# A decoder on one core: rounded queries and keys stored once each, and sixteen experts computed by three products of rounded parts

**Profile.** The page is one execution under the profiler, slowest core; times in us unless marked ns, Lnnn a source line. Parts: engine busy times, 40 slices in busy tenths (PEclk is TensorE's granted clock), DMA queues, the critical chain, the costliest instruction groups (busy, mean ns, idle before and its releaser), DMA issues. The chain is left out here.

```text
span 2019.7 us, 26665 instructions
## 1 busy us (share of the span) xinstructions
PE 1537.0 (76%) x9178; PEld 983.1 (49%) x9178; DVE 1154.1 (57%) x2219; ACT 875.4 (43%) x1114; POOL 266.1 (13%) x293
## 2 busy tenths in 40 slices
PE   7936888637888856999267539999860599999993
PEld 4622333212333525888133213333440599999993
DVE  3637888538887123111286547777112577777774
ACT  2202777313777321111243205666421466666661
POOL 0010000010000002444000010000006022212221
PEclk9976999876999687999678658999765799999997
DMA  7553331153331053775500142321033777777763
GB/s 233 217 181 64 74 70 33 43 139 58 64 64 33 14 208 107 178 190 140 136 0 31 63 93 49 62 50 33 6 131 123 211 218 214 210 214 202 215 184 94
DMA packets 197365, 234.79 MB, mean 116 GB/s; under 512 B 27154, under 2 KB 143508, under 8 KB 197268
## 3 DMA queue, kind: packets, MB, share of 16 engines
q1 hardware_dynamic: 180900, 212.83, 37.1%
q0 software_dynamic: 14304, 18.65, 5.5%
q10 hardware_dynamic: 2064, 2.10, 0.3%
HBM read 169.11 MB, written 64.01 MB: 115 GB/s over the span
## 5 line engine op out<-in xcount | busy, mean ns | idle before, releaser
L1906 PE MATMUL mx_ps<-mx_x_hi,mx_up_hi 128*128 128x256 f32 x736 | 206.7, 281 | 12.0 <-DVE mx_x_lo L2005 12.0
L1906 PE MATMUL mx_ps<-mx_x_lo,mx_up_hi 128*128 128x256 f32 x736 | 206.5, 281 | 0.0
L1906 PE MATMUL mx_ps<-mx_x_hi,mx_up_lo 128*128 128x256 f32 x736 | 206.5, 281 | 0.0
L825 DVE CUSTOM_DVE_ANT_0 x1a_masked<-x1a_ps,mask_q 128x512 f32<-128x512 f32 x256 | 166.5, 688 | 63.5 <-PE x1a_ps L711 62.8
L828 DVE TENSOR_REDUCE x0a_shift<-x0a_ps 128x1 fp32r<-128x512 f32 x256 | 164.7, 685 | 33.9 <-PE x0a_ps L711 25.2
L828 DVE TENSOR_REDUCE l0a_shift<-l0a_ps 128x1 fp32r<-128x512 f32 x256 | 164.7, 685 | 33.8 <-PE l0a_ps L711 24.9
L798 ACT ACTIVATE x1a_probs<-x1a_ps 128x1024 f32<-128x1024 f32 x128 | 124.4, 1022 | 106.0 <-PE x1a_ps L729 105.9
L798 ACT ACTIVATE l0a_probs<-l0a_ps 128x1024 f32<-128x1024 f32 x128 | 123.9, 1022 | 98.4 <-PE l0a_ps L723 95.8
L798 ACT ACTIVATE x0a_probs<-x0a_ps 128x1024 f32<-128x1024 f32 x128 | 123.9, 1023 | 70.0 <-PE x0a_ps L723 67.4
L1906 PEld LDWEIGHTS mx_ps<-mx_x_hi,mx_up_hi 128*128 128x128 f32 x736 | 139.5, 190 | 12.4 <-issue 12.4
L1997 DVE TENSOR_TENSOR mx_up_lo<-mx_staged,mx_up_hi 128x1024 fp32r<-128x1024 f32 x92 | 112.1, 1219 | 51.5 <-ACT mx_up_hi L1948 50.6
(11 more groups left out here) (343 smaller groups left out, 2928.9 us busy)
## 6 DMA issues: line engine op xcount, KB each, us to landing
mx_staged<-in_L_ffn_gate_up_w SPq DMA_DIRECT2D x184, 256.0 KB, 4.1
mx_staged<-in_L_ffn_down_w SPq DMA_DIRECT2D x46, 512.0 KB, 5.6
ee_up<-in_L_ffn_w SPq DMA_DIRECT2D x32, 512.0 KB, 4.9
x_k<-pr_x_hi SPq DMA_DIRECT2D x32, 256.0 KB
ee_down<-in_L_ffn_w SPq DMA_DIRECT2D x16, 512.0 KB, 3.9
l0a_q<-q_parts SPq DMA_DIRECT2D x32, 192.0 KB, 4.7
l0a_k<-l_k SPq DMA_DIRECT2D x32, 192.0 KB, 5.3
x0a_q<-q_parts SPq DMA_DIRECT2D x32, 192.0 KB, 4.7
```

The lines of the kernel that those rows point to most:

```text
L825: nc.vector.tensor_tensor_reduce(masked[:, j], ps[:, bank], masks[0][:, sc], 1.0, LEAST, ALU.add, ALU.max, largest[:, m:m + 1]).then_inc(m ...
L1906: last = nc.tensor.matmul(ps[:, 2 * (pair % 2) + which, f * SLOTS:(f + 1) * SLOTS], w[:, par, pair, k, which, cols], x[:, par, k], start=( ...
```

**Old kernel.**

| what | value |
|---|---|
| time, median of 3 runs | 2011.78 us (2007.99 to 2031.47) |
| profiled execution | 2021.44 us, span 2019.7 us |
| TensorE busy | 1537.0 us, 76% |
| VectorE busy | 1154.1 us, 57% |
| ScalarE busy | 875.4 us, 43% |
| GpSimd busy | 266.1 us, 13% |
| mean granted TensorE clock | 0.866 |
| DMA | 234.79 MB, mean 116 GB/s |

**Task.**

```python
# three attentions of this form (16 heads of 16; the first with 8 key heads, the last masked)
scores = jnp.einsum('bhqd,bhkd->bhqk', q, k) / HD ** 0.5
attn = jax.nn.softmax(scores, axis=-1)
ctx = jnp.einsum('bhqk,bhkd->bhqd', attn, v)
...
# first layer's experts: E = 16, DFF = 512, cap = 64 tokens for each expert and batch
router_logits = jax.nn.silu(hidden_states @ router_w1) @ router_w2
expert_probs = jax.nn.softmax(router_logits.transpose(0, 2, 1), axis=-1)
expert_weights, token_indices = jax.lax.top_k(expert_probs, cap)
...
expert_inputs = jax.vmap(lambda h, i: h[i])(hidden_states, token_indices)
gate = jax.nn.silu(jnp.einsum('becd,edf->becf', expert_inputs, w1))
value = jnp.einsum('becd,edf->becf', expert_inputs, w2)
expert_out = jnp.einsum('becf,efd->becd', gate * value, w3)
```

**Modification.** Queries and keys: `store_heads` writes each part once, so a head has 32 rows in DRAM and not 48. The attention's loads put the doubled part in place, with two transfers where there was one. Experts: the weights of an expert come in three pieces of 128 x 1024; ScalarE rounds each to float32r, VectorE subtracts to get the remainder, and the same is done with the transposed rows and with the gated product. Each product becomes three float32r matmuls. The first expert's weights are loaded ahead of the two copies of x to DRAM, and are rounded and split before the top-k search. Rows are gathered into four buffers and not three, and the first up-half of the next expert comes before the down-product of this one.

```diff
-def store_heads(sp, dst, order, parts, m, b, stored):
-    for r, part in enumerate(order):
+def store_heads(sp, dst, parts, m, b, stored):
+    for r, part in enumerate(parts):
         sp.dma_start(dst[m * P // HD:(m + 1) * P // HD, r * HD:(r + 1) * HD, b * S:(b + 1) * S],
-                     parts[part].bitcast(FP32)).then_inc(stored, 16)
+                     part.bitcast(FP32)).then_inc(stored, 16)
...
-                    store_heads(sp, l0_q, (0, 1, 0), (q_hi[:, par, m], q_lo[:, par, m]), m, b, q_stored[par])
+                    store_heads(sp, l0_q, (q_hi[:, par, m], q_lo[:, par, m]), m, b, q_stored[par])
...
@@ attention_stage, load_heads(i)
-                    half = slice(j * HALF, j * HALF + ROWS_H)
-                    sp.dma_start(q4[half, 2 * g:2 * g + 2].bitcast(FP32),
-                                 q_parts[g * GH + j:(g + 1) * GH:2, :, b * S:(b + 1) * S].rearrange("h r t -> r h t"))\
-                      .then_inc(heads_loaded[g], 16)
-                    kv = k_parts[g * 2:g * 2 + 2] if rep == 2 else k_parts[g * GH + j:(g + 1) * GH:2]
-                    sp.dma_start(k4[half, 2 * g:2 * g + 2].bitcast(FP32),
-                                 kv[:, :, b * S:(b + 1) * S].rearrange("h r t -> r h t")).then_inc(heads_loaded[g], 16)
+                    first = j * HALF
+                    heads = slice(g * GH + j, (g + 1) * GH, 2)
+                    for to, of in ((slice(first, first + 2 * HD), slice(0, 2 * HD)),
+                                   (slice(first + 2 * HD, first + ROWS_H), slice(0, HD))):
+                        sp.dma_start(q4[to, 2 * g:2 * g + 2].bitcast(FP32),
+                                     q_parts[heads, of, b * S:(b + 1) * S].rearrange("h r t -> r h t"))\
+                          .then_inc(heads_loaded[g], 16)
+                    kv = slice(g * 2, g * 2 + 2) if rep == 2 else heads
+                    for to, of in ((slice(first, first + HD), slice(0, HD)),
+                                   (slice(first + HD, first + ROWS_H), slice(0, 2 * HD))):
+                        sp.dma_start(k4[to, 2 * g:2 * g + 2].bitcast(FP32),
+                                     k_parts[kv, of, b * S:(b + 1) * S].rearrange("h r t -> r h t"))\
+                          .then_inc(heads_loaded[g], 16)
...
@@ experts_stage, tensor engine
+            def way_up(e, u):
...
+                for which in range(2):
+                    for f in range(2):
+                        for k in range(KC):
+                            for w, x in ((w_hi, rows_hi), (w_hi, rows_lo), (w_lo, rows_hi)):
+                                last = nc.tensor.matmul(ps[:, 2 * u + which, f * N:(f + 1) * N], part(w, which, f, k), x[:, par, k],
...
             turn(0)
+            way_up(0, 0)
+            turn(1)
             for e in range(E0):
...
+                way_up(e, 1)
                 if e + 1 < E0:
-                    turn(e + 1)
...
+                    way_up(e + 1, 0)
+                way_down(e)
+                if e + 2 < E0:
+                    turn(e + 2)
...
@@ scalar engine
+            for p in (0, 1, DOWN):
+                round_piece(0, p)
             act.wait_ge(shift_done, 1)
...
             for e in range(E0):
...
+                open_gate(e, 1)
+                round_act(e, 1)
                 if e + 1 < E0:
-                    keep_rows(e + 1)
+                    round_piece(e + 1, DOWN)
+                    open_gate(e + 1, 0)
+                    round_act(e + 1, 0)
+                if e + 2 < E0:
+                    round_piece(e + 2, 0)
+                    round_rows(e + 2)
+                    round_piece(e + 2, 1)
...
@@ vector engine
+            def split_piece(e, p):
+                dve.wait_ge(rounded[p], e + 1)
+                nc.vector.tensor_tensor(w_lo[:, e % 2, p], staged[:, e % 2, p], w_hi[:, e % 2, p].bitcast(FP32), op=ALU.subtract)\
+                  .then_inc(split[p], 1)
+
+            for p in (0, 1, DOWN):
+                split_piece(0, p)
             dve.wait_ge(logits_ready, B)
...
+                multiply(e, 1)
+                if e + 1 < E0:
+                    split_piece(e + 1, 1)
+                split_act(e, 1)
+                if e + 1 < E0:
+                    multiply(e + 1, 0)
+                    split_piece(e + 1, DOWN)
+                    split_act(e + 1, 0)
+                dve.wait_ge(down_ready, e + 1)
...
-        gathered = [ctx.enter_context(nc.semaphore(f"gathered{j}")) for j in range(3)]
+        gathered = [ctx.enter_context(nc.semaphore(f"gathered{j}")) for j in range(4)]
```

More of the change, by code:

```diff
@@ L118, in _ @@
                 for m in range(2):
-                    store_heads(sp, l0_q, (0, 1, 0), (q_hi[:, par, m], q_lo[:, par, m]), m, b, q_stored[par])
+                    store_heads(sp, l0_q, (q_hi[:, par, m], q_lo[:, par, m]), m, b, q_stored[par])
                 sp.wait_ge(k_lo_done, b + 1)
-                store_heads(sp, l0_k, (0, 0, 1), (k_hi[:, par], k_lo[:, par]), 0, b, k_stored[par])
+                store_heads(sp, l0_k, (k_hi[:, par], k_lo[:, par]), 0, b, k_stored[par])
                 if b + 2 < B:
@@ L126, in _ @@
                     sp.wait_ge(x0_lo_done, 2 * b + m + 1)
-                    store_heads(sp, x0_k, (0, 0, 1), (x0_hi[:, par, m], x0_lo[:, par, m]), m, b, x0_stored[par])
+                    store_heads(sp, x0_k, (x0_hi[:, par, m], x0_lo[:, par, m]), m, b, x0_stored[par])
                 for m in range(2):
                     sp.wait_ge(x1_lo_done, 2 * b + m + 1)
-                    store_heads(sp, x1_k, (0, 0, 1), (x1_hi[:, par, m], x1_lo[:, par, m]), m, b, x1_stored[par])
+                    store_heads(sp, x1_k, (x1_hi[:, par, m], x1_lo[:, par, m]), m, b, x1_stored[par])
                 if b + 2 < B:
@@ L134, in _ @@
             for par in range(2):
[L135 to L138, removed]
+                sp.wait_ge(q_stored[par], 64 * (B // 2))
+                sp.wait_ge(k_stored[par], 32 * (B // 2))
+                sp.wait_ge(x0_stored[par], 64 * (B // 2))
+                sp.wait_ge(x1_stored[par], 64 * (B // 2))
         @block.tensor
@@ L229, in _ @@
                 if b >= 2:
-                    act.wait_ge(q_stored[par], 96 * (b // 2))
+                    act.wait_ge(q_stored[par], 64 * (b // 2))
                 nc.scalar.activation(q_hi[:, par], banks(b, Q), ACT.Copy).then_inc(q_hi_done, 1)
@@ L236, in _ @@
                 if b >= 2:
-                    act.wait_ge(k_stored[par], 48 * (b // 2))
+                    act.wait_ge(k_stored[par], 32 * (b // 2))
                 nc.scalar.activation(k_hi[:, par], banks(b, K)[:, 0], ACT.Copy).then_inc(k_hi_done, 1)
@@ L243, in _ @@
                 if b >= 2:
-                    act.wait_ge(x0_stored[par], 96 * (b // 2))
+                    act.wait_ge(x0_stored[par], 64 * (b // 2))
                 for m in range(2):
@@ L250, in _ @@
                 if b >= 2:
-                    act.wait_ge(x1_stored[par], 96 * (b // 2))
+                    act.wait_ge(x1_stored[par], 64 * (b // 2))
                 for m in range(2):
@@ L265, in _ @@
                 if b >= 2:
-                    dve.wait_ge(q_stored[par], 96 * (b // 2))
+                    dve.wait_ge(q_stored[par], 64 * (b // 2))
                 nc.vector.tensor_tensor(q_lo[:, par], banks(b, Q), q_hi[:, par].bitcast(FP32), op=ALU.subtract)\
@@ L270, in _ @@
                 if b >= 2:
-                    dve.wait_ge(k_stored[par], 48 * (b // 2))
+                    dve.wait_ge(k_stored[par], 32 * (b // 2))
                 nc.vector.tensor_tensor(k_lo[:, par], banks(b, K)[:, 0], k_hi[:, par].bitcast(FP32), op=ALU.subtract)\
@@ L295, in _ @@
                 if b >= 2:
-                    dve.wait_ge(x0_stored[par], 96 * (b // 2))
+                    dve.wait_ge(x0_stored[par], 64 * (b // 2))
                 for m in range(2):
@@ L326, in _ @@
                 if b >= 2:
-                    dve.wait_ge(x1_stored[par], 96 * (b // 2))
+                    dve.wait_ge(x1_stored[par], 64 * (b // 2))
                 for m in range(2):
@@ L386, in _ @@
                     sp.wait_ge(lo_done, 2 * b + m + 1)
-                    store_heads(sp, dst, (0, 1, 0), (hi[:, b % 2, m], lo[:, b % 2, m]), m, b, stored[b % 2])
+                    store_heads(sp, dst, (hi[:, b % 2, m], lo[:, b % 2, m]), m, b, stored[b % 2])
             for par in range(2):
-                sp.wait_ge(stored[par], 96 * (B // 2))
+                sp.wait_ge(stored[par], 64 * (B // 2))
         @block.gpsimd
@@ L461, in round_heads @@
                 if b >= 2:
-                    act.wait_ge(stored[b % 2], 96 * (b // 2))
+                    act.wait_ge(stored[b % 2], 64 * (b // 2))
                 for m in range(2):
@@ L531, in split_heads @@
                 if b >= 2:
-                    dve.wait_ge(stored[b % 2], 96 * (b // 2))
+                    dve.wait_ge(stored[b % 2], 64 * (b // 2))
                 for m in range(2):
@@ L706, in max_scores @@
                 if pair == 0 and sc == 0:
```

(153 more changed lines are left out.)

**After the run.** Run time went down by 2.6%.

The changed kernel took 1967.67 us (1961.92 to 1971.58) against 2018.93 us for the kernel before, each the median of four executions: a ratio of 0.974, 95% interval 0.969 to 0.979. The profiled execution took 1968.03 us with a span of 1966.3 us.

| stage | before us | after us | difference |
|---|---|---|---|
| projections | 145.3 | 127.3 | -18.0 |
| first attention (l0a) | 227.9 | 229.7 | +1.9 |
| queries of the second (x0q) | 68.9 | 67.9 | -1.0 |
| second attention and residual (x0a, x0n) | 288.8 | 289.7 | +1.0 |
| experts (ee) | 246.4 | 213.0 | -33.4 |

The account below looks back on a forecast made before the run. TensorE was taken to bound the kernel in the experts' loop. The terms -38 + 4 - 19 - 4 + 5 = -52 us gave about 1960 us, between 1938 and 1984, with chance 0.70 for faster by over 2%.

Parts of the forecast that it names:

- The loop: Experts' loop, bound by TensorE: three products of rounded parts replace each float32 product, 12.0 to 9.6 us per expert, -38 us.
- The rival: Experts' loop: ScalarE and VectorE alternate, 14.0 us per expert, loop 32 us longer, about 2030 us; no separate chance given.
- Rounding ahead of the search: Router: ScalarE and VectorE round and split three pieces before the top-k search starts, +4 us on the path.
- The stores of the projections: End of projections: dropping every third store clears the backlog; stage ends about 6 us after the arithmetic, 19 us earlier.
- The two later query stages: Query stages after the projections: each loses a last store, -4 us together.
- Eight loads for four in each attention: Start of each attention stage: eight loads issued instead of four, 0.4 us each, about +5 us over three stages.

**Why the prediction was right.**

The main cause of the measured 0.974 is the experts' loop, 39 us shorter, and in it the price of a product on TensorE, which makes 27.8 of them. The second cause is the end of the projections, 16 to 18 us earlier. An expert has 24 whole products and about 0.5 us of transposes. With float32 products in the new order (the next expert's first up-half ahead of this one's down-product) and a fourth gather buffer, it took 10.80 us: (10.80 - 0.5) / 24 = 0.43 us for a product. With three products of rounded parts it took 9.07 us: (9.07 - 0.5) / 24 = 0.36 us, or 0.12 us for each of the three. The Trainium skill, in "FP8 and Floating Point Precision", section "TensorE Precision Notes", says that a true float32 product takes four passes through the array. By that it would cost 4/3 of three one-pass products, which is an estimate; the runs show 0.43 / 0.36 = 1.2, so the direction agrees and the size does not, and the measured 1.2 counts.

- **The loop, forecast -38 us, measured -39.1** (187.5 to 148.4 us). The forecast took 12.0 us per expert before, 9.6 after, with TensorE as the bound. The bound held: TensorE is busy for all but 1.5 us of the new loop. The difference of 2.4 us was right, but by luck, since both its numbers were too large by half a microsecond. The start was 11.54 us per expert and not 12.0, which included the loop's ends; and the small waits allowed for did not come, so 9.07 us and not 9.6. The forecast also put the whole gain down to the products. With float32 kept and only the new order and the fourth gather buffer taken over, the loop took 176.2 us: 27.8 us of the gain are thus the products, 1.7 us per expert, and 11.3 us are the order with its buffer. Of these 11.3, 8.0 are the wait for the gated product that the order hides (8.9 us before, 0.9 with it); the other 3.3 are TensorE's busy time, 177.8 us before and 174.5 with it, and why that fell is not shown.
- **The rival, rounding that does not overlap, at 14 us per expert, did not happen.** The forecast feared that ScalarE's and VectorE's work would add up instead of running beside TensorE's. With two of three products left out and all rounding kept, most experts took 7.5 us. The margin to TensorE's 9.07 is 1.6 us.
- **Rounding ahead of the search, forecast +4 us.** The two profiles give +5.8 us from the stage's start to its first product, 46.7 to 52.5. Over all profiles, that stretch is 46.7 to 49.7 us without this rounding (four kernels) and 50.5 to 52.5 with it ahead (three), means of 47.9 and 51.5: +3.5 us. The router before it varies by some microseconds from run to run. So the size was about right, but the cause is not settled: with this rounding moved behind the search the stretch was still 50.9 us, and the loads that now lie ahead of the copies of x were not tried alone.
- **The stores of the projections, forecast -19 us, -18.0 in the two profiles.** The forecast read a backlog of stores behind finished arithmetic, and that held: the arithmetic ends at 121.6 us before and 121.2 after, and the stage ended 24 us after it before and ends 6 us after it now. The size is a little less than one profile says: with the old stores the stage ended at 141.6 to 145.3 us in four kernels, with the new ones at 127.2 to 127.4 in four, 16 us on the mean.
- **The two later query stages, forecast -4 us, measured -1.0 and -3.2.** Over four profiles with the old stores and four with the new the two together give -5.8 us. The forecast gave no working for its 4 us beyond a last store each.
- **Eight loads for four in each attention, forecast +5 us: this term was too large.** From the first load to the first product it took 7.0 us before and 7.4 after in the first attention, 7.2 and 7.1 in the second, 7.4 and 6.9 in the third. The smaller transfers land sooner, in 3.3 to 3.6 us where the larger took 4.7 to 5.3, and at the start of the stages this pays for the extra issues. The three attentions together took 721.6 us before and 721.7 after. Over four profiles with the old loads and four with the new the means are 721.4 and 723.4 us, single ones lie between 718.9 and 726.8, so a cost of some 2 us is not ruled out.

The forecast of -52 us lies closer to the measured -51 than its terms do to theirs: the 5 us for the loads hardly came, the stores gave 3 us less than forecast on the mean of the profiles, and the two largely cancel. With the stores changed alone the kernel took 2004.45 us (ratio 0.992), with the experts changed alone 1984.44 us (0.980); the product, 0.973, is the whole within the intervals.

**What to carry to other kernels.**

Where TensorE is busy all the time with float32 products, three products of rounded parts can cost less than one (here 0.36 us for 0.43), if ScalarE and VectorE have the time for the rounding: count their work per iteration against TensorE's new time, not its old. An order that prepares one iteration further ahead can need one more buffer as well, or it moves the wait to the gather (here the loop took 181.8 us with three buffers and 176.2 with four). A stage that ends long after its arithmetic, because its stores are still being issued, gains by what it no longer stores; look at when the last store is issued, not at the mean bandwidth.

**What was not expected of the hardware.**

The residual stage behind the second attention (x0n) took 60.3 us in one kernel's profile and 53.3 us in another's, with the same program in this stage and the same attention ahead of it. The windows over it show the granted clock of TensorE, a mean of the levels 1.2 and 2.4 GHz, at 0.67 and 0.76 of full speed; the matmuls are the same in number. First the changed kernel:

```profile
core 0: us, PE busy (x) PEld busy (x) DVE busy (x) ACT busy (x) POOL busy (x), PEclk, DMA share, GB/s
654.40:714.70 60.30, 50.60 (x160) 31.71 (x160) 13.77 (x56) 18.65 (x30) 0.24 (x3) 0.67 0.11 40
```

Then the kernel with the first expert's rounding behind the search, which does not touch this stage:

```profile
649.20:702.50 53.30, 43.78 (x160) 27.92 (x160) 13.78 (x56) 18.73 (x29) 0.23 (x2) 0.76 0.12 45
```

TensorE's busy time makes 6.8 of the 7.0 us. Why the clock differed is not shown. In the two profiles before and after the change, this stage took the long form (60.8 and 60.3 us) and the residual stage of the third attention the short one (52.3 and 53.5 us), so the difference between them holds none of it. A single profile of another kernel can be off by 7 us for this alone: with the experts changed alone both stages took the long form (60.6 and 59.3 us).

With one product of three left, TensorE waits between bursts, and its granted clock over the loop fell from 0.99 to 0.74; the mean matmul of that product rose from 291 to 368 ns. TensorE's busy time fell less than its work, from 146.8 to 84.4 us for 1212 and 444 matmuls.
